# A feature-interaction kernel: the store of H2 to memory moves from SyncE's queue to ScalarE's

## The edit

The function that stores H2 moves from SyncE's program to ScalarE's. ScalarE waits for H2 to be complete (`h_rest`), issues the two transfers on its own queue, and goes on; it does so ahead of its copy for the first unit of the next step. SyncE waits for their landing where it used to issue them, between the loads of x0rep and those of h2rep.

```diff
@@ SyncE
-            def store_h2(m):
-                sp.wait_ge(h_rest, (m + 1) * QUARTERS)
-                for side in range(2):
-                    sp.dma_start(h2_dram[:, side * N:(side + 1) * N], h2full[side * REST:side * REST + F, :]).then_inc(h2_stored, 16)
-                sp.wait_ge(h2_stored, (m + 1) * 32)
...
                     for g in range(2):
                         after_unit(step, 2 + g)
                         load_x0(n + 1, g)
-                    store_h2(n + 1)
+                    sp.wait_ge(h2_stored, (n + 2) * 32)
                     for g in range(2):
                         after_unit(step, 6 + g)
                         load_h2(g)
...
-            store_h2(0)
+            sp.wait_ge(h2_stored, 32)
@@ ScalarE
+            def store_h2(m):
+                act.wait_ge(h_rest, (m + 1) * QUARTERS)
+                for side in range(2):
+                    act.dma_start(h2_dram[:, side * N:(side + 1) * N], h2full[side * REST:side * REST + F, :]).then_inc(h2_stored, 16)
...
                 if step.has_next:
+                    store_h2(n + 1)
                     copy_for_pool(Step(n + 1, 1 - buf), 0, 0, n * UNITS + 6)
...
             for q in range(QUARTERS):
                 heads(q, ps[:, q, :], 0, 0)
+            store_h2(0)
             act.wait_ge(cols_in, 16)
             copy_for_pool(Step(0, 0), 0, 0, 0)
```

More of the change, by code:

```diff
@@ L262, in run @@
                     units_done = [n * UNITS + t + 1 for t in (2, 3, 6, 7)]
-                    for value in (n + 1, (n + 2) * QUARTERS, (n + 2) * 32, *units_done):
+                    for value in (n + 1, (n + 2) * 32, *units_done):
                         sp.compute_val(value)
```

## What the kernel has to compute

```python
for gw, gb, cw, cb in layers:          # three layers
    H = jnp.einsum('bhd,de->bhe', X0, gw) + gb
    Xn = jnp.einsum('bhd,bmd,ohm->bod', H, X, cw) + cb[None, :, None]
    pools.append(Xn.sum(axis=-1))
    X = Xn
rep = jnp.concatenate(pools, axis=-1)
return rep @ fcW.T + fcb
```

## The kernel as it stood

| what | value |
|---|---|
| device time, median of 3 runs | 1070.66 us (1065.19 to 1074.13) |
| time of the profiled execution, its span | 1075.35 us, 1073.5 us |
| busy: TensorE, VectorE, GpSimd, ScalarE | 947.8 (88%), 781.3 (73%), 789.0 (73%), 222.2 us (21%) |
| TensorE idle before L347 (contract), before L324 (spread_v) | 80.3, 28.8 us |
| chain that ended last, largest shares | DMA h2rep<-h_scratch 46%, DMA h_scratch<-h2full 24% |
| moved by DMA | 238.36 MB, mean 222 GB/s, all but 0.15 MB by one queue (q1) |
| KB of one step: x0rep, h2rep, x0t, store of H2 | 2 x 1440 + 468, 2 x 1440 + 480, 2 x 156, 2 x 78 |

### One profiled run, no edit

One profiled execution on the slowest core, in us unless ns is written; L12 is line 12 of the kernel. 1 busy time (PEld: TensorE's weight loads), 2 busy tenths in 40 slices (PEclk: granted clock), 3 DMA queues, 4 the chain that ended last, 5 costly groups with the idle time before them and its releaser, 6 DMA issues.

```text
span 1073.5 us, 13507 instructions
## 1 busy us (share of the span) xinstructions
PE 947.8 (88%) x4320; PEld 358.5 (33%) x4320; DVE 781.3 (73%) x977; ACT 222.2 (21%) x585; POOL 789.0 (73%) x300
## 2 busy tenths in 40 slices
PE   5967998899998889998889899889889998888986
PEld 4322333333333333333333333333333333333321
DVE  3447787787788777778777877877787797777764
ACT  2311212122212212221221222122122212212200
POOL 2647787777788877778787777977777788777763
PEclk9988999899999999999999999999999999999999
DMA  7556665666666566666666666665666666566640
GB/s 167 215 163 220 220 228 206 230 258 227 228 232 229 229 236 250 223 227 234 230 233 246 241 226 229 235 226 230 256 236 224 230 232 232 233 252 231 230 175 33
DMA packets 34961, 238.36 MB, mean 222 GB/s; under 512 B 4371, under 2 KB 5125, under 8 KB 19421
## 3 DMA queue, kind: packets, MB, share of 16 engines
q1 hardware_dynamic: 34949, 238.21, 60.4%
HBM read 232.68 MB, written 5.51 MB: 222 GB/s over the span
## 4 chain that ended last, share of the span: by engine, by line
DMA 72%; DVE 13%; issue 7%; SPq 7%; PE 1%; DVEq 0%
DMA h2rep<-h_scratch 46%; DMA h_scratch<-h2full 24%; DVE prod L517 5%; SPq L243 5%; DVE hsplit L498 4%; DVE prod L523 2%; DVE h2full L504 1%; DMA vt_scratch<-cw_vt 1%; SPq L252 1%; PE ps L347 1%; DMA sel_raw<-sel_dram 1%; SPq L224 0%; DVE const_row L549 0%; DVEq L494 0%; DVEq L513 0%
## 5 line engine op out<-in xcount | busy, mean ns | idle before, releaser
L347 PE MATMUL ps<-prod,c 120*64 120x512 f32 x3072 | 716.6, 613 | 80.3 <-DVE prod L523 68.0
L615 POOL TENSOR_TENSOR prod<-hpool,h2rep 120x1536 f32<-120x1536 f32 (+1 forms) x128 | 371.6, 2914 | 204.3 <-DMA h2rep<-h_scratch 203.3
L615 POOL TENSOR_TENSOR prod<-hpool,x0rep 120x1536 f32<-120x1536 f32 (+1 forms) x128 | 372.1, 2930 | 34.9 <-DMA x0rep<-x0e_dram 31.4
L347 PEld LDWEIGHTS ps<-prod,c 120*64 120x64 f32 x3072 | 210.5, 139 | 501.0 <-issue 365.2
L517 DVE TENSOR_TENSOR prod<-ps,h2rep 120x1536 f32<-120x1536 f32 x128 | 224.0, 1750 | 162.0 <-DMA h2rep<-h_scratch 162.0
L517 DVE TENSOR_TENSOR prod<-ps,x0rep 120x1536 f32<-120x1536 f32 x128 | 223.9, 1750 | 88.4 <-DMA x0rep<-x0e_dram 83.8
L444 ACT COPY hpool<-ps 120x512 f32<-120x512 f32 x128 | 75.1, 587 | 760.0 <-PE ps L324 740.7
L324 PE MATMUL ps<-hsplit,sel 104*120 104x512 f32 x256 | 94.4, 450 | 28.8 <-DVE h2full L504 28.8
L498 DVE TENSOR_TENSOR hsplit<-ps,hsplit 39x256 fp32r<-39x256 f32 x256 | 107.9, 422 | 5.7
L431 ACT CAST hsplit<-ps 39x256 fp32r<-39x256 f32 x256 | 93.5, 365 | 5.0 <-POOL hsplit L601 3.3
L324 PEld LDWEIGHTS ps<-hsplit,sel 104*120 104x120 f32 x256 | 37.2, 185 | 137.8 <-issue 81.0
(11 more groups left out here) (43 smaller groups left out, 176.7 us busy)
## 6 DMA issues: line engine op xcount, KB each, us to landing
x0rep<-x0h_dram SPq DMA_DIRECT2D x64, 1440.0 KB
h2rep<-h_scratch SPq DMA_DIRECT2D x64, 1440.0 KB
h2rep<-h_scratch SPq DMA_DIRECT2D x32, 480.0 KB
x0rep<-x0e_dram SPq DMA_DIRECT2D x32, 468.0 KB
x0t_sb<-x0t_dram SPq DMA_DIRECT2D x64, 156.0 KB, 15.1
h_scratch<-h2full SPq DMA_DIRECT2D x64, 78.0 KB
cw_vt<-cw_dram SPq DMA_DIRECT2D x1, 624.0 KB, 5.9
cw_sb<-cw_dram SPq DMA_DIRECT2D x1, 624.0 KB, 18.5
```

Of the source, the lines that this page charges most:

```text
L347: last = nc.tensor.matmul(acc[side * O:(side + 1) * O, :], weights[0:k, w, :], rhs[0:k, side, :], start=(t % 4 == 0 and i == 0), stop=(t i ...
L615: nc.gpsimd.tensor_tensor(out=prod[:, t % BUFS, 1, own, :], in0=hpool[:, j, :].unsqueeze(1).to_broadcast([K, tiles, N]), in1=reps[layer][: ...
```

## Expected

Memory was taken as the bound: 7.35 MB a step at 255 GB/s is 28.8 us, 2.5 us under the 31.28 us step. Over 31 steps that makes 78 us, so 1070.7 - 78 = 992 us, range 975 to 1020 us.

## Measured

The kernel now needs 3.5% less time.

The changed kernel takes 1031.05 us (median of 4 runs, 1026.32 to 1040.26) beside 1070.54 us (median of 4); the ratio is 0.9646, with a 95% interval of 0.9566 to 0.9725. It is faster by 39.5 us, half of the 78 us that were forecast.

A forecast was written before the change was run, and what follows sets the result against it.

The forecast's parts named there:

- the 78 us that were forecast: Whole kernel: 2.5 us saved in each of 31 steps, taken from 1070.7 us to give 992 us.
- the empty queue between the x0 loads and the reload: Mid-step: until the reloads flow, memory moves 53 GB/s for 2.3 us; a second queue for the store closes this.
- perhaps 3 us after its issue: Store of H2 on its second queue: lands before the x0 loads are through, against 6.92 us from issue to landing.
- the 2.5 us in the sum: Each step: 28.8 us at the full memory rate is 2.5 us less than the 31.28 us step.
- the full 255 GB/s: Memory over a whole step: 7.35 MB at the rate of a full stretch takes 28.8 us.
- TensorE would allow 27.9 us a step: TensorE: idle time of 80.3 + 28.8 us in its two largest rows is 3.4 us a step, leaving 27.9 us.
- ScalarE's issues cost nothing: ScalarE: two store issues a step fit between its copies, which have slack, as it is busy for 21%.

## Looking back

### Why the direction was right and the size wrong

The forecast was 992 us (975 to 1020), the changed kernel took 1031.05 us. The main cause of the measured outcome: SyncE may issue the reload of H2 (the broadcasting loads into h2rep) only when the store of H2 has landed. On SyncE's queue the store landed after the x0 loads that stood ahead of it, and the next reload started on an empty queue, with two microseconds at 0 GB/s in each step. On ScalarE's queue the store lands sooner by about 1 us: from its issue to the issue of the reload 6.37 us pass where 7.31 us passed. SyncE then issues the reload, on average, 0.86 us before the last x0 load has landed, where it was 0.50 us after. The step falls from 31.46 to 30.35 us, by 1.11 us. From the sixth store to the last that makes 27.6 us, and the start, where the first two stores waited 19.7 and 21.0 us and now wait 9.2 and 9.5 us, makes 13.9 us, both in the profiled executions; the medians differ by 39.5 us. Put in order, the kernels that keep the wait for the store agree on it (in the last row the x0 loads change as well):

| kernel | store to reload, us | step, us |
|---|---|---|
| before | 7.31 | 31.46 |
| store on ScalarE | 6.37 | 30.35 |
| the same with half of the store's bytes | 6.12 | 30.11 |
| the same with half of its packets and bytes | 5.65 | 29.88 |
| the same, whole store, x0 loads in 4 KB rows | 5.51 | 29.35 |

What holds the store is in the packet records. The full rate of the large loads isn't that of all 16 DMA engines. From 250 to 950 us of the changed kernel ten or eleven packets of 12 KB are in flight for 512 of the 700 us, and more for 2 us; a 1440 KB part of the reload issued at 501.25 us has one increment of its semaphore soon after the issue (502.44 us) and ten when it lands (510.51 to 510.91 us); and such a packet takes 0.46 us, so ten at a time make 267 GB/s, beside the 255 and 270 GB/s of two full stretches with a DMA share of 0.61 and 0.64. So ten engines of the 16 carry the large loads. By the same records the store is spread wider: 18 of its 78 packets start at once, and 60, six for each of ten engines, start late (the records don't name a packet's engine; the counts and the times say it). Averages, us after the store's issue:

```
kernel                             early packets  late packets   landed
before (SyncE's queue)             0.86 to 1.55   6.07 to 6.82   7.29
store on ScalarE                   0.86 to 1.81   3.35 to 5.65   6.35
half of the store's bytes          0.86 to 1.49   3.38 to 5.45   6.10
half of its packets and bytes      0.86 to 1.18   3.36 to 4.81   5.63
x0 loads in 4 KB rows              0.87 to 1.64   3.37 to 4.87   5.49
```

In the queue of the loads the late packets start when the x0 loads are over. In a queue of their own the first of them starts after 3.4 us, whatever its size and whatever the rows of the loads, and the rest follow in 2.3 us, or in about 1.5 us when there are half as many or when the x0 packets are a third as long.

Point by point:

- **That the empty queue between the x0 loads and the reload was the cost, and that a second queue would shrink it: right.** Memory was at 0 GB/s for 2 us and is at 5 GB/s for 0.8 us.
- **"I expect it to land before the x0 loads are through, perhaps 3 us after its issue": the first half right, the size wrong.** It lands 6.4 us after its issue, 0.9 us before the x0 loads. This is the step that failed first: of the hole in each step only a part was won, 1.11 us of the 2.5 us in the sum. With the x0 loads taken out of the loop the store lands in 2.2 us, so it is the loads in flight that hold it. Halving its bytes took only 0.25 us off, halving packets and bytes 0.7 us, cutting the x0 rows from 12 to 4 KB 0.9 us. The packet records above show why a queue of its own helps so little: 60 of the 78 packets go through the ten engines that carry the x0 loads, and start 3.35 to 5.65 us after the issue. The Trainium skill, "DMA: Bandwidth & Descriptors", section "Queues, rings and completion order", says that each DMA engine goes round between the queues packet by packet, and that a completion lands only after that engine's earlier writes across its queues. The trace agrees with the turns for the 2.3 us in which the late packets start: with 4 KB packets beside them it is 1.5 us. The completion's wait is the smaller part: the store has landed 0.7 us after its last packet starts, where it was 0.5 us on SyncE's queue. What holds the first of the late packets for 3.4 us, where the early ones start after 0.9 us, no run here tells.
- **That a closed hole would leave the full 255 GB/s all the time, for a step of 28.8 us: wrong.** Rates read in the full stretches between pauses didn't hold when the loads overlapped for long. With the reload issued without waiting for the store, 9 us before the x0 loads were through, no stretch was idle, and memory moved 228 GB/s, with a step of 31.97 us; the kernel took 1133.9 us. With no stores in the loop at all it took 1129.6 us; that kernel with one wait added, for the x0 loads to land ahead of the reload, took 1050.8 us. With the wait for the store kept and the scratch tensor in two halves, as in the kernel that took 1133.9 us, the time was 1032.8 us, so the layout isn't the reason. A short overlap kept the rate: with x0 loads in 4 KB rows the reload was issued 2.6 us ahead of their landing, no stretch of the step looked at fell under 160 GB/s, and the average was 251 GB/s.
- **That TensorE would allow 27.9 us a step: wrong.** Idle time ahead of two rows isn't all idle time that can go. Without x0 loads in the loop, in one execution, and with memory at 133 GB/s, a step still took 29.37 us, with TensorE's contraction (33%) and GpSimd's products (32%) on the chain. So by this run at most 31.46 - 29.37 = 2.1 us of a step could be had, not 2.5, and the kernel with x0 rows of 4 KB, at 29.35 us and 999.82 and 1002.21 us in its two faster executions, has them all.
- **That ScalarE's issues cost nothing: right.** The copy for GpSimd starts 0.91 us after the store's issue (526.36 and 525.45 us), where it was 0.87 us (520.89 and 520.02).

What stays open is why loads that overlap are slower. The packet records give the sign of it but not the reason (12,288-byte packets that start between 250 and 950 us, from the profiled execution of each; that of the kernel without stores was its slowest, 1225.92 us):

```
kernel                                  mean us   share over 0.6 us
before                                    0.510     0.14
after                                     0.500     0.10
reload without waiting for the store      0.542     0.21
no stores in the loop                     0.646     0.48
no stores, with the pause                 0.503     0.12
```

The same packet takes longer when the engines stand in different loads: in the changed kernel its mean is 0.96 us in the first microsecond of the reload's packets, and its median over the run 0.46 us. The engines also fall out of step: eight or nine of these packets are in flight for 29 of the 700 us in the changed kernel and for 183 us in the one that doesn't wait for the store, and ten or more for 514 and 354 us. Whether they meet in the source rows, in the banks of memory or at the destination wasn't tried, and neither was a cut of the loads that gives them more than ten engines, though at 267 GB/s those ten are what the forecast's full rate rests on.

### What to carry to other kernels

A small store that gates a large reload shouldn't stand in the queue of the loads ahead of it; but a second queue doesn't carry it past loads already in flight: here it bought 1 us of the 5 us between 7.3 us behind the loads and 2.2 us without them. When a profile shows a pause between transfers, take its length as a ceiling for the gain and ask what the rate becomes when the transfers touch: a little overlap gained (a reload issued as the x0 loads land, in the kernel without stores, left a step of 30.87 us; 0.9 us ahead it was 30.35 us, and 2.6 us ahead, in the kernel with 4 KB rows, 29.35 us), 9 us of it lost more than the pause had cost. Ask also how many DMA engines a full rate stands for before taking it as the rate of memory: a DMA share of only 0.61 and 0.64 in full stretches was the sign of it here. And read the floor of a step from a run that leaves the disputed transfers out, not from summed idle rows.

### What the runs showed of the hardware that was not expected

- Adding a wait made a kernel faster by some 75 us: 1125.97 us in the three fastest executions without, and 1050.84 us with a pause between two streams of loads of 12 KB rows.
- Loads of 1440 KB were carried by ten of the 16 DMA engines: ten or eleven of their packets in flight for 512 of 700 us, 0.46 us each, which is 267 GB/s.
- Loads in rows of 4 KB cost little of an engine's rate: a packet of 4,096 bytes takes 0.159 us and one of 12,288 bytes 0.460 us (medians), 25.8 and 26.7 GB/s an engine. With its shorter pauses that kernel moved 250 to 258 GB/s in every 30 us between 310 and 460 us, the changed kernel 240 to 243.
- A store of 156 KB on a queue of its own took 2.2 us with no x0 load in flight and 6.4 us beside them.
